# A fused image-and-text layer on one core: value rows of 320 bytes, another start, another order

**Trace summary.** The page is one execution under the profiler, slowest core; times in us unless marked ns, Lnnn a source line. Parts: engine busy times, 40 slices in busy tenths (PEclk is TensorE's granted clock), DMA queues, the critical chain, the costliest instruction groups (busy, mean ns, idle before and its releaser), DMA issues. The chain is left out here.

```text
span 1688.3 us, 53701 instructions
## 1 busy us (share of the span) xinstructions
PE 1485.4 (88%) x18772; PEld 1416.2 (84%) x18772; DVE 1347.3 (80%) x3098; ACT 1104.7 (65%) x2209; POOL 960.3 (57%) x1508
## 2 busy tenths in 40 slices
PE   4677799999999898999899989998899899899866
PEld 3577799898989898998889988987898898888766
DVE  5666789898888887988798888987798888788643
ACT  2244677776677676777576767767577676766643
POOL 2122357566556645665565666664575666467556
PEclk8688899999999999999999999999999999999988
DMA  5269899888988997899799898999789889988871
GB/s 119 57 99 138 133 140 156 137 145 152 150 135 157 142 127 143 144 148 145 128 157 135 156 154 133 167 146 127 132 156 138 148 145 143 125 157 135 125 86 36
DMA packets 702658, 227.65 MB, mean 135 GB/s; under 512 B 617470, under 2 KB 673854, under 8 KB 702394
## 3 DMA queue, kind: packets, MB, share of 16 engines
q1 hardware_dynamic: 702394, 224.23, 84.1%
HBM read 121.64 MB, written 89.64 MB: 125 GB/s over the span
## 5 line engine op out<-in xcount | busy, mean ns | idle before, releaser
L973 PE MATMUL bank<-wqkv,xnT 128*126 128x384 f32 (+1 forms) x1728 | 354.1, 349 | 4.1 <-issue 3.7
L1067 PE MATMUL bank<-wtok,xT 128*98 128x258 f32 x2304 | 312.9, 292 | 10.3 <-DVE xT L747 8.7
L630 POOL TENSOR_TENSOR mixp<-mixf,mixp 128x364 fp32r<-128x364 f32 x192 | 185.9, 979 | 225.8 <-ACT mixp L947 225.7
L1067 PEld LDWEIGHTS bank<-wtok,xT 128*98 128x98 f32 x2304 | 296.1, 172 | 13.6 <-DVE xT L747 10.0
L973 PEld LDWEIGHTS bank<-wqkv,xnT 128*126 128x126 f32 (+1 forms) x1728 | 295.0, 185 | 13.7 <-issue 4.6
L818 DVE TENSOR_TENSOR qkvt<-bank,bqkv 126x384 f32<-126x384 f32 (+1 forms) x288 | 158.4, 551 | 61.0 <-PE bank L973 58.4
L870 ACT ACTIVATE arena<-qk,ymask 128x768 f32<-128x768 f32 x192 | 163.9, 926 | 63.9 <-DMA qk<-qkv_dram 63.9
L890 ACT ACTIVATE xcols<-xim 84x640 f32<-84x640 f32 (+1 forms) x192 | 125.8, 692 | 46.9 <-DMA xim<-in_x 46.8
L572 POOL TENSOR_TENSOR ve<-mv,small 126x3 f32<-126x3 f32 (+1 forms) x160 | 44.0, 275 | 187.2 <-DVE mv L840 133.2
L742 DVE TENSOR_REDUCE xs<-xim 84x14 f32<-84x1792 f32 x64 | 128.8, 2012 | 20.9 <-ACT xim L902 20.8
L574 POOL TENSOR_TENSOR rs<-ve,small 126x3 f32<-126x3 f32 (+1 forms) x160 | 136.4, 853 | 12.5
(11 more groups left out here) (118 smaller groups left out, 3392.4 us busy)
## 6 DMA issues: line engine op xcount, KB each, us to landing
xim<-in_x SPq DMA_DIRECT2D x128, 294.0 KB
qk<-qkv_dram SPq DMA_DIRECT2D x48, 768.0 KB, 8.3
qkv_dram<-qkvt SPq DMA_DIRECT2D x96, 378.0 KB
arena<-qkv_dram SPq DMA_DIRECT2D x384, 48.0 KB, 4.6
qkv_dram<-qkvt SPq DMA_DIRECT2D x48, 336.0 KB
o_dram<-probs SPq DMA_DIRECT2D x288, 48.0 KB, 1.9
out<-h SPq DMA_DIRECT2D x96, 126.0 KB
on<-o_dram SPq DMA_DIRECT2D x64, 126.0 KB
```

The source lines that it names most:

```text
L630: mix_lo.done(P.tensor_tensor(mixp[:, w, 1, kk, :], mixf[:, kk, :], mixp[:, w, 0, kk, :].bitcast(F32), ALU.subtract))
L973: ins = mm(psum, left(a, k), right(b, k), start=t == 0, stop=t == len(terms) - 1)
L1067: ins = mm(place("tok", c)[0:PT, 0:E + 2], xT[:, a, i0:i0 + GRID // 2, :].rearrange("p i w -> p (i w)"), wtok[:, b, ch, :], start=t == 0, ...
```

**Old kernel.**

| | us |
|---|---|
| median of two runs | 1689.62 (1684.12 to 1695.13) |
| the profiled execution | 1690.14 |
| its span, first to last instruction | 1688.3 |
| PE busy | 1485.4 (88%) |
| DVE busy | 1347.3 (80%) |
| ACT busy | 1104.7 (65%) |
| POOL busy | 960.3 (57%) |
| DMA queue, share of 16 engines | 84.1% |

**Computes.**

```
h = layernorm((layernorm(patches(x)) * g1 + b1) @ W + b) * g2 + b2   # 64 x 196 x 256
h = concat(h, txt)                                          # 64 x 273 x 256
n = layernorm(h)
Q, K, V = n @ Wq.T + bq, n @ Wk.T + bk, n @ Wv.T + bv       # each token: 16 heads x 16
a = softmax(Q K^T / 4) V                                    # per token, 16 x 16 scores
h = h + (a as 16 x 273 x 16, read again as 273 x 256) @ Wo.T + bo
n = layernorm(h);  p = n shifted by one token, 0 ahead of the first
r = sigmoid((mu_r * n + (1 - mu_r) * p) @ W_r.T)
k = square(relu((mu_k * n + (1 - mu_k) * p) @ W_k.T))
out = h + r * (k @ W_v.T)
```

**Modification.** Value rows: a group of `vb` becomes 80 numbers (320 bytes): four values of 16 numbers each within an aligned 64 bytes, then the four ones and zeros, then 12 unused numbers. `av` still reads 68 columns, `rec` and `osb` read their PSUM result in the new layout. Start: `primed` is raised first and the first `load` waits for nothing; ScalarE clears `hc`, `qx` and `zT`, GpSimd the value rows, and `pt2` ahead of the first `hb`; the column sum is one VectorE reduction and one matmul; TensorE waits for `ready` only ahead of the first `tok`. The square weights follow the first three embeddings (two, three and two of them), through five spare banks; ScalarE makes the high parts and the bias copies, VectorE the low parts. The raw weights lie in `hb` and `pt2`. AT and BANK are new.

```diff
--- before
+++ after
+VROW = 5 * HD
...
-AT = dict(load=[0], xcols=[699, 744, 889], sq=[1924], ssq=[2156], sqm=[2587, 3577], x=[1025, 1386, 1538], xh=[1455,
-    1598, 1692], xl=[1563, 1809, 1821], tok=[2032, 3076], stat=[3182], statc=[3436], statr=[3542], rstd1=[3820],
-    txt=[4845], yn=[4057, 4097], st2=[4161, 4266], mv2=[4687, 5237], rstd2=[6108], hg=[5828, 6127], h=[6217, 6266],
-    hdma=[6713], st3=[10404, 10455, 10543], mv3=[10562, 10615, 10681], rstd3=[11067], xn=[11483, 11505, 11565],
-    xt=[11581, 11640], xnh=[11718, 12149], xnl=[11880, 12268], hb=[13606], qkv=[12454, 12529, 12976, 13234, 13762,
-    13806], qb=[12649, 12672, 13189, 13432, 13967, 14072], qkv_out=[13451, 14230, 14385], qk_in=[15295],
-    v_in=[16260], qplace=[16585, 16618], kspread=[16459, 16473, 16536, 16555], s=[16680, 16862], mx=[16839, 16866],
-    sub=[16918, 17001], exp=[17008, 17092], pt=[17135, 17181], ptc=[17249, 17256, 17429, 17453], av=[17370, 17468],
-    rec=[17532, 17645], osb=[17636, 17703], o_out=[18344], o_in=[23211], ont=[23660, 23663], onh=[23803, 23819],
-    onl=[23903, 23991], wo=[24220, 24248, 24638], h2=[24510, 24653, 24736], st4=[24648, 24773, 25005], mv4=[24732,
-    25040, 25075], rstd4=[25474], z=[25501, 25503, 25664], zt=[25967, 26049], carry=[24579], ztc=[26324, 26574],
-    d=[26506, 26575], edge=[26799], mix=[26917, 27022, 27575, 27870], mixh=[27393, 27398, 27926, 28742],
-    mixl=[27473, 27630, 28277, 29208], k=[27765, 27842], kr=[28137, 28353], ksq=[28612, 29889], kah=[28811, 30158],
-    kal=[29981, 30222], r=[30208, 30769, 30917], rt=[30939, 30994, 31229], val=[30926, 31265, 31317], rv=[31073,
-    31425, 31520], add=[31694, 31773, 32169], out=[33381, 33639, 33666])
-
-BANK = dict(x=[7, 6, 3], tok=[3, 6], stat=[7], xt=[5, 1], qkv=[1, 5, 0, 5, 0, 4], s=[1, 4], pt=[1, 4], av=[1, 2],
-    ont=[7, 4], wo=[5, 4, 2], zt=[1, 2], k=[2, 0], r=[4, 5, 0], val=[2, 4, 0])
+AT = dict(load=[0], xcols=[1345, 1388, 1607], sq=[2596], ssq=[2858], sqm=[3415, 4248], x=[1817, 2019, 2235],
+    xh=[1848, 2327, 2533], xl=[2074, 2593, 2661], tok=[2893, 3830], stat=[3940], statc=[4050], statr=[4305],
+    rstd1=[4411], txt=[8023], yn=[4758, 4836], st2=[4981, 5034], mv2=[5433, 5999], rstd2=[6371], hg=[6625, 6861],
+    h=[6868, 6960], hdma=[7063], st3=[10962, 11342, 11356], mv3=[11065, 11397, 11434], rstd3=[11873], xn=[12040,
+    12043, 12181], xt=[12258, 12294], xnh=[12466, 12535], xnl=[12759, 12786], hb=[16417], qkv=[13041, 13154, 13772,
+    14109, 14497, 14527], qb=[13342, 13376, 14009, 14120, 14637, 14838], qkv_out=[13386, 14854, 14929],
+    qk_in=[15678], v_in=[16977], qplace=[17149, 17224], kspread=[17070, 17106, 17203, 17246], s=[17531, 17701],
+    mx=[17623, 17710], sub=[17716, 17726], exp=[17794, 17831], pt=[17914, 17953], ptc=[18007, 18037, 18144, 18161],
+    av=[18175, 18232], rec=[18186, 18538], osb=[18451, 18546], o_out=[18883], o_in=[23572], ont=[24528, 24562],
+    onh=[24548, 24569], onl=[24813, 24817], wo=[24929, 25291, 25299], h2=[25035, 25379, 25541], st4=[25320, 25562,
+    25782], mv4=[25513, 25709, 25863], rstd4=[26354], z=[26444, 26487, 26572], zt=[26592, 26720], carry=[26795],
+    ztc=[26852, 27151], d=[27079, 27171], edge=[27332], mix=[27723, 27748, 28355, 28501], mixh=[27856, 27897, 28679,
+    29568], mixl=[28081, 28111, 29157, 30005], k=[28326, 28668], kr=[28815, 28976], ksq=[29009, 29274], kah=[29629,
+    29655], kal=[30193, 30691], r=[30965, 31327, 31852], rt=[31487, 31570, 32292], val=[31853, 31943, 32008],
+    rv=[31998, 32072, 32489], add=[32264, 32700, 32900], out=[32565, 33050, 33990])
+
+BANK = dict(x=[5, 7, 2], tok=[7, 2], stat=[5], xt=[6, 5], qkv=[4, 1, 6, 3, 4, 3], s=[0, 1], pt=[1, 4], av=[1, 6],
+    ont=[1, 3], wo=[3, 6, 5], zt=[1, 6], k=[4, 0], r=[3, 6, 4], val=[0, 1, 3])
...
-        arena = sb("arena", [128, GR * (4 * HD + AVW)])
+        arena = sb("arena", [128, GR * (4 * HD + VROW)])
         kb = arena[:, 0:GR * 4 * HD].rearrange("p (g y k) -> p g y k", y=4, k=HD)
-        vb = arena[:, GR * 4 * HD:].rearrange("p (g y d) -> p g y d", y=4, d=HD + 1)
+        vrow = arena[:, GR * 4 * HD:].rearrange("p (g c) -> p g c", c=VROW)
+        vb = vrow[:, :, 0:4 * HD].rearrange("p g (y d) -> p g y d", y=4)
...
-        WEIGHTS_AT = divmod(AT["xt"][0], QUAD)
+
+        WEIGHTS_AT = []
+        for image in (0, 0, 1, 1, 1, 2, 2):
+            v = min(AT["tok"][1] + IMG * image + 1, AT["xt"][0])
+            WEIGHTS_AT.append(min((QUAD * (v // QUAD + more) + step for more in range(2) for step in STEPS
+                                   if QUAD * (v // QUAD + more) + step >= v)))
+
+        def weights_due(q, s):
+            return [n for n, v in enumerate(WEIGHTS_AT) if v == QUAD * q + s]
...
-        rawsq = arena[:, 2560:2560 + 7 * 2 * E].rearrange("p (n a e) -> p n a e", n=7, a=2)
+        rawsq = [hb[:, :, :, :].rearrange("p c i e -> p (c i) e")[:, 2 * n:2 * n + 2, :] for n in range(4)]
+        rawsq += [pt2[:, 8 * n:8 * n + 8, :, :, :].rearrange("p (a b) x r q -> p a (b x r q)", a=2) for n in range(3)]
...
-                        after(x_stats, q, k - 1, 1)
+                        if q * IPQ + k > 0:
+                            after(x_stats, q, k - 1, 1)
...
+            for sem, base in primed:
+                pool.sem_inc(sem, base)
...
-            for t in (hc, mv3, mv4, qx, pt2, zT):
-                c = prep(P.memset(t[:], 0.0))
+            for t in (mv3, mv4):
+                prep(P.memset(t[:], 0.0))
+            c = prep(P.memset(vrow, 0.0))
             pool.wait_ge(prep_pool, c)
-            for sem, base in primed:
-                pool.sem_inc(sem, base)
-            pool.sem_inc(cleared, 1)
+            c = prep(P.tensor_copy(vrow[:, :, 4 * HD:AVW], ymask[:, :].unsqueeze(1).broadcast_to((128, GR, 4))))
+            assert c == POOL_ALL, c
...
+                            pool.wait_ge(prep_pe, 2 + len(WEIGHTS))
+                            P.memset(pt2[:], 0.0).then_inc(probs_clear, 1)
...
-                prep(V.tensor_scalar(scaled[:, ch, :], raw[:, ch, :], lnt[:, ch:ch + 1], None, ALU.mult))
+                c = prep(V.tensor_scalar(scaled[:, ch, :], raw[:, ch, :], lnt[:, ch:ch + 1], None, ALU.mult))
+            dve.wait_ge(prep_dve, c)
+            prep(V.tensor_reduce(wsum, scaled.rearrange("p c e -> p e c"), AX.X, ALU.add))
...
-            for ch in range(KCH):
-                c = prep(V.tensor_tensor(scaled[:, ch, :], scaled[:, ch, :], wsum, ALU.subtract))
+            c = prep(V.tensor_tensor(scaled, scaled, wsum.unsqueeze(1).broadcast_to((128, KCH, E)), ALU.subtract))
...
-            dve.wait_ge(cleared, 1)
+            dve.wait_ge(prep_act, ACT_CLEAR)
+            dve.wait_ge(prep_pool, POOL_ALL)
...
+            def square_weight(n):
+                for k in range(2):
+                    src, hi, lo = square_parts(n, k)
+                    dve.wait_ge(prep_act, ACT_CLEAR + 2 * n + 2)
+                    c = prep(V.scalar_tensor_tensor(out=lo, in0=src, scalar=SCALE.get(n, 1.0), in1=hi.bitcast(F32),
                                                     op0=ALU.mult, op1=ALU.subtract))
...
-                c = prep(V.memset(vb, 0.0))
-                dve.wait_ge(prep_dve, c)
...
-                        val = place("av", part)[:, 0:2 * AVW * (b1 - b0)].rearrange("p (t d) -> p t d", d=HD + 1)
+                        rows = place("av", part)[:, 0:2 * AVW * (b1 - b0)].rearrange("p (t c) -> p t c", c=AVW)
+                        val, total = rows[:, :, 0:4 * HD].rearrange("p t (y d) -> p t y d", y=4), rows[:, :, 4 * HD:AVW]
+                        rs = rsum[:, t0:t1].rearrange("p (t y) -> p t y", y=4)
...
-                                                      rsum[:, t0:t1].unsqueeze(2).broadcast_to((128, t1 - t0, HD)), ALU.mult))
+                            o_sb.done(V.tensor_tensor(osb[:, b0:b1, :, :].rearrange("p b (x y) d -> p (b x) y d", y=4), val,
+                                                      rs.unsqueeze(3).broadcast_to((128, 2 * (b1 - b0), 4, HD)), ALU.mult))
...
-            act.wait_ge(cleared, 1)
+            count = [0]
+
+            def prep(ins):
+                ins.then_inc(prep_act, 1)
+                count[0] += 1
+                return count[0]
+
+            act.wait_ge(prep_pool, 5)
+            for t in (hc[:, :, :, :].rearrange("p c i e -> p (c i e)"), qx[:, :, :, :].rearrange("p g x k -> p (g x k)"),
+                      zT[:, 0, :], zT[:, 1, :]):
+                c = prep(A.activation(t, ident[0:t.shape[0], 0:1].broadcast_to(t.shape), ACT.Copy, scale=0.0))
+            assert c == ACT_CLEAR
+            act.wait_ge(prep_act, c)
+
+            def square_weight(n):
+                act.wait_ge(prep_pe, 3 + n)
+                for k in range(2):
+                    src, hi, lo = square_parts(n, k)
+                    c = prep(A.activation(hi, src, ACT.Copy, scale=SCALE.get(n, 1.0)))
...
-                                             vb[:, g, :, :].rearrange("p y d -> p (y d)"), start=True, stop=True)
```

(81 more changed lines are left out.)

46 lines of the change are left out of this document (16 added, 30 removed).

**Effect.** Change in run time: -3.2%.

| | before | after |
|---|---|---|
| median, us | 1691.28 | 1634.08 |
| runs, lowest to highest | 1684.12 to 1709.95 | 1624.67 to 1647.96 |
| profiled execution, us | 1690.14 | 1632.5 |
| its span, us | 1688.3 | 1630.7 |
| mean granted clock | 0.945 | 0.970 |

The ratio of after to before is 0.9681, with a 95% interval of 0.9643 to 0.9719: 57 us or 3.2% less. The forecast was 1640 us.

A forecast was written before the change was run, and what follows sets the result against it. TensorE, busy 1075.3 of 1165 us, was taken as the bound, its idle time mostly `ont` waiting on a DRAM round trip. 1690 - 17 (start) - 33 (steady part) = 1640 us; range 1604 to 1676.

The forecast's parts named there:

- The order: Steady part: the new AT order saves net 2.3 us a quad over 14.5 quads, 33 us, bounds 0 and 68.
- `k[0]` ahead leaves 1.8 us of the `ont` wait: Steady part, TensorE: 1.40 us more work ahead of each `ont` removes 2.9 of 4.7 us a quad.
- the charge of 0.6 us a quad: Steady part: cost of an extra VectorE job before `osb` and of only `k[1]` between `ont` and `wo`.
- The value rows: `v_in` transfers: aligned 64-byte blocks may move faster, but attention work hides them, so nothing for the sum.
- `av` has no transfer among its longer waits: Steady part: products reading the values hardly wait for their transfer, so faster blocks gain 0.
- fourth case: Rival: faster `v_in` blocks clear SyncE's queue sooner and the whole `ont` wait goes; 1605 us, chance 0.15.
- The start: Before the steady part: earlier first embedding and load, square weights spread over three images; -17 us, bounds -10 and -23.
- (a): Start: ScalarE takes over some of GpSimd's clears, which had stalled VectorE's token-weight scalings; -1.9 us.
- (b): Start: column sum by one VectorE reduction (1.7 us) and a sixth of the matmuls (0.9), before 5.37; -2.8 us.
- (c): Start: the image loads earlier and its transposes don't wait for `ready`, so the embedding follows sooner; -1.4 us.
- (d): Start: spreading the seven square weights removes a 16.9 us block and adds 6; first `xt` near 72 us.
- One sign called wrong: TensorE, steady part: `ont` waits gone but the idle time at `s` instead would show the forecast wrong; no size given.

The follow-up runs named there:

- the old order: The changed kernel with the order and bank tables of the kernel before, so only the new start and value rows; 1656.81 us, ratio 0.9822.
- that swap: The changed kernel with the `qk_in` transfer issued ahead of `o_in` on SyncE; 1884.47 us, 1.1191 of the kernel before.
- the early-clear kernel: The changed kernel with GpSimd clearing the value rows first of all and raising the semaphores last; 1630.34 us, 0.9688 of the kernel before.

**Why the prediction was right in the sum and wrong in its terms.**

**The sum** of 1640 us stood 6 us over the median, but two of its terms were off by about as much in opposite directions. That it came so near is luck.

**The order: -33 us forecast, -19 measured alone** (0.9886; -26 when `k[0]` is taken back from the changed kernel). The step "`k[0]` ahead leaves 1.8 us of the `ont` wait" held: 2.1. Of the three waits the second chunk's is left (1.36 us at 469.50) as forecast, but the third's too (1.93). The step that failed is the charge of 0.6 us a quad for what comes instead: `s` took 1.3 more and `wo` 0.8. So the idle time fell by 1.4 us a quad and not by 2.3, and a part of that is the `av` waits. In its place stands a gain that the prediction did not price: after long `ont` waits the clock had fallen, and the `k` group now reads

```profile
L1026 PE MATMUL bank<-mixp,wkfT 128*128 128x364 f32 x576 | 122.0, 349 | 1.8 <-POOL mixp L667 1.7
```

against 134.3 us at 394 ns. The mean clock of 0.97 had stood in the earlier trace rows; what pulled it down was not asked.

**The value rows: 0 forecast, about -19 measured** (rows moved by 4 bytes, 5 to 34 us; the old order points to the same). The failed step is the one that calls the transfer hidden: "`av` has no transfer among its longer waits". The cover was not always there: waits that end with a landing of values make 0.5 us a quad in the kernel before and 0.6 with the 4 bytes, 7 to 9 of the 19 us, but only 0.1 in the kernel before with the new order. By what way the rest comes is not shown. The price was set for blocks within an aligned 64 bytes, which the changed kernel does not have; its blocks, 32 bytes off, still came near the fast end (71 GB/s or more at less than half the share). The "fourth case" of the prediction's sentence on that rule is its rival in which the whole `ont` wait goes; it did not come.

**The start: -17 forecast, -15 measured.** (a) The scalings no longer stop: 1.90 us for six. But GpSimd's clear moved onto the replications, 1.9 us: raising the semaphores first, which the prediction took at nothing, put GpSimd's work 4.2 us back. (b) The reduction was set at 1.7 us by a row over other data and took 2.80. (c) The image's transposes no longer wait for `ready`, but on TensorE they stood behind the twelve matmuls that need the replications, to 21.42; of the 1.4 us little came. So the first embedding started at 24.16, not 22.2, and the second load 4.2 us earlier, not 6.5. (d) The spread cost 7.9 us by the fifth load (3.7 later after 4.2 earlier), against 6; the block's 16.9 were 19.0 by the loads (34.2 to 15.2 us from the fifth to the sixth). The first `xt` is at 75.79, not 72:

```profile
24.16 1.22 PE L1118 MATMUL bank<-wtok,xT 128*98 128x258 f32 x5 [1.55 <-DVE xT L770]
...
75.79 0.70 PE L1134 MATMUL bank<-ident,xn 126*128 126x126 f32 x5
```

**The signs.** A quad of about 95 us was 94.2; 64-byte blocks well above 56 GB/s were 71 to 77; no clears on VectorE, true, though a clear beside it. One sign called wrong came as well: idle time at `s`. 15.2 + 19 + 19 = 53 of the 57 us are accounted for by single runs; as each 19 is uncertain by more than 10 us, the rest lies within their intervals, and the split is no closer than that.

**Left open:** by what way the value rows save the part of their 19 us that the `av` waits do not show, and whether 0.962, with every block within an aligned 64 bytes, is really under 0.968. Not tried: a later `s` in TensorE's order.

**What to carry to other kernels.**

Price a wait on TensorE with the matmuls behind it: look at the granted clock in the microseconds after the pause, and count a long pause cut in two as a possible gain even where the idle time stays. Where a wait has several conditions, set each one's end beside the start before calling a transfer hidden. Start small blocks in SBUF at multiples of 32 bytes at least, better of 64 (landing after 4.7, 4.0 and 3.0 us with 4 bytes off, 32 bytes off and none), and count from the tile's address in the built program, not from the tile's own start.

**What was not expected of the hardware.**

64-byte blocks that start 4 bytes off a multiple of 32 take twice the DMA share at a lower rate (1.74 at 58 GB/s against 0.82 at 71), and blocks at multiples of 64 are quicker still: 23.1, 14.5 and 10.9 ns for a packet on the mean. Four small transfers issued right behind a transfer of 128-byte blocks took 6.06 us to issue in place of about 1.5, and that swap cost some 250 us. Raising the semaphores held GpSimd's first work back from 0.80 us, in the early-clear kernel, to 4.96:

```profile
4.96 0.73 POOL L566 MEMSET qkvt<- 20x768 f32 x1 [4.44 <-issue]
```
